# 19 slices of an up-projection's weights kept on chip, and a chunk order of 4, 4, 4, 2, 2 tiles

## The chip, the cores and the metric

The kernel runs on the 8 cores of one Trainium2 chip, each core on its own 2048 x 1024 sequence of the batch of 8, with all weights. A core has five engines that run their own instruction lists and meet at semaphores: TensorE (PE) multiplies, VectorE (DVE) scans and reduces, ScalarE (ACT) evaluates functions and copies, GpSimd (POOL) does elementwise work, SyncE (SP) issues most transfers. The metric is the device time in microseconds of the slowest core, median of several runs.

## The reference

For each of the 8 sequences (2048 tokens of 1024 features), with LN a layer norm without weights:

```
u      = LN(x)
delta  = softplus(u @ Wd.T + bd)                        # 2048 x 1024
a_pos  = softplus(a_log) + 1e-4                         # 1024 x 16
state  = exp(-delta * a_pos) * state + delta * b_param * u     # 16 states per feature, token by token
y      = sum of the 16 states
x1     = x + LN(y @ Wo.T + bo)
v      = LN(x1)
gate   = silu(bitlinear(v, w_gate));  up = bitlinear(v, w_up)      # 1024 -> 4096
out    = x1 + LN(bitlinear(gate * up, w_down))                     # 4096 -> 1024
```

bitlinear quantizes its input per token to 8-bit integers (scale 127 / max|x|) and its weight to -1, 0, 1 by round(w / mean|w|), clipped. The mean is over the whole matrix: a weight's ternary values can't be made before all of it has been summed.

## The kernel before

A tile is 128 tokens, 16 in all. The attention part goes in chunks of 256 or 512 tokens (CHUNK, line 29: 2, 4, 4, 4, 2 tiles), the feed-forward part tile by tile.

**Stage A of a chunk.** VectorE takes the statistics of each tile of x (lane a), POOL normalizes it, TensorE turns it (line 375), ScalarE copies it to `s_uT` (541). Then come eight groups of the projection to delta, one for each 128 features: eight matmuls (388), four ScalarE steps for the softplus (554 to 559), POOL's sum of two terms (875), and when all eight are there POOL's product of delta and u (882).

**Scans.** A chunk has 128 of them: 8 groups of features by 16 states. For each, ScalarE makes the decay exp(-a delta) (571), POOL the product with b (893), VectorE runs the scan over the chunk's tokens (725), starting from `s_state`, which POOL copies from the previous chunk's last column (902). TensorE adds each four scans by four matmuls with the identity (401); after 16 ScalarE copies y out (580). All 5 chunks make 640 scans.

**Stage C of a tile.** TensorE projects y by Wo (421), then two layer norms and the first quantization (lines 731 to 765 and 905 to 924), the turn of the integers (433) and their copy (598).

**Feed-forward of a tile.** 16 groups of eight matmuls for gate and up (457), silu (632), their product (800), maximum and scale (804 to 817), four turns (476), eight groups for down (492), the last layer norm, and a store that adds to x1 already in `out`. TensorE's list has gate and up of tile t + 1 ahead of down of tile t.

**Weights.** Each matrix is 32 slices of 128 x 1024 f32 (512 KB). Every slice is loaded twice into a ring of five (`stg`, 311). The first time (P1) either ScalarE (607) or VectorE (773) sums |w|; after all 32, TensorE adds over partitions (443) and VectorE makes the scale (783 to 786). The second time (P2) POOL scales and rounds by adding a magic constant (933) and ScalarE takes the sign (618), into `s_tg` and `s_tu` for gate and up and through `s_tq` to DRAM for down, from where down's ternary values are read back for each tile (329). The order of P1 and P2 steps is PSEQ.

**The order on each engine** is fixed by a string per engine (ORDER_SP and so on): a letter names a lane (a first norm, b delta, s scans, p weights, c, d, e stage C, g feed-forward, ...), a number repeats it. SP's list is in order too: a load that waits for a buffer holds up all behind it. `s_uT` and `s_dl` have two buffers of 512 tokens, one for even and one for odd chunks; STAGES is the order in which chunks use `s_x`, `s_t0` and the square weight buffer `s_w`.

Of the kernel before, what the change touches and what calls it, by code (L numbers as in the profile page):

```python
# [28 lines left out]
CHUNK = (2, 4, 4, 4, 2)  # L29
# [75 lines left out]
WSEQ = [("A", 0)] + [e for e in STAGES[2:] if e != ("C", NQ - 1)]  # L105
W_OF = {e: i for i, e in enumerate(WSEQ)}
W_OF["A", 1] = 0
W_OF["C", NQ - 1] = W_OF["C", NQ - 2]
# [38 lines left out]
def build_nc():  # L147
# [23 lines left out]
    with ExitStack() as es:  # L171
# [80 lines left out]


# [589 lines left out]
        def _(h):  # L843
# [82 lines left out]
            def weights():  # L926
                for i, (what, wi, j) in enumerate(PSEQ):
# [3 lines left out]
                    if j == 0:  # L931
                        h.wait_ge(v_m, 2 * wi + 2)
# [81 lines left out]
```

## Time and profile before

| | us |
|---|---|
| median of 3 runs | 1390.74 (1386.77 to 1419.63) |
| profiled execution | 1389.46 |
| its span, core 3, the slowest | 1387.9 (the eight: 1376.5 to 1387.9) |
| busy in the span: TensorE, VectorE, ScalarE, POOL | 1027.6, 1017.7, 893.7, 797.0 |
| DMA | 223.94 MB, 218.38 MB of it read from HBM |

Busy is the time in which an engine executes at least one instruction; it says nothing of which wait sets the end, since the stretches of the program have different limits. The windows below cut the span at landmarks of the program, so that the fullest engine of each stretch can be seen; the groups by shape give what one instruction takes. A granted clock of 1.0 is 2.4 GHz, 0.5 is 1.2 GHz.

### The profile page before, as it was taken

The numbers are of one execution on the slowest core, as the hardware profiler recorded it, in microseconds if no ns is written. First come the engines' busy times: TensorE is split into PE (matmuls) and PEld (weight loads), VectorE is DVE, ScalarE is ACT, GpSimd is POOL, SyncE is SP. The second block draws the span as 40 slices with busy tenths as digits, with TensorE's granted clock in tenths as the row PEclk, the third lists the DMA queues.
The fourth block names the chain that finished last, engine by engine and source line by source line (L and its number), as shares of the span: only waits on it lengthen the run. The fifth ranks groups of instructions, "written<-read, shape, count | busy, mean of one in ns | idle before, by whom it ended". The sixth has DMA issues, their size and how long they took to land.

```text
span 1387.9 us, 21088 instructions; the slowest of 8 cores (1376.5 to 1387.9 us)
## 1 busy us (share of the span) xinstructions
PE 1027.6 (74%) x5094; PEld 473.7 (34%) x5094; DVE 1017.7 (73%) x1262; ACT 893.7 (64%) x1346; POOL 797.0 (57%) x1244
## 2 busy tenths in 40 slices
PE   2253242262876435899999999998999999999995
PEld 1121110020333112343444444444544444444442
DVE  2687998776896758987888887898888878644230
ACT  2788768889789767489564645666855665622211
POOL 2767669999544999848545354654757544223001
PEclk9676565575899656999999999999999999999998
DMA  8677957879975996765325144551725324315434
GB/s 191 196 244 170 275 193 236 268 237 288 266 201 176 227 278 211 217 154 122 86 67 158 31 146 134 109 168 31 170 62 180 113 56 137 122 31 152 130 99 121
DMA packets 69386, 223.94 MB, mean 161 GB/s; under 512 B 7441, under 2 KB 11921, under 8 KB 69266
## 3 DMA queue, kind: packets, MB, share of 16 engines
q1 hardware_dynamic: 58642, 197.43, 44.8%
q0 software_dynamic: 10624, 25.17, 11.9%
q8 instruction: 43, 0.70, 0.2%
q14 instruction: 77, 0.63, 0.2%
HBM read 218.38 MB, written 20.97 MB: 172 GB/s over the span
## 4 chain that ended last, share of the span: by engine, by line
PE 28%; DVE 23%; issue 17%; POOL 13%; ACT 10%; DMA 7%; DVEq 1%; SPq 0%; POOLq 0%; ACTq 0%
DVE s_s L725 16%; PE p_gu L457 15%; PE p_dn L492 7%; POOL s_dun L893 6%; DMA s_td<-tdq 3%; POOL stg L933 3%; ACT p_ab L571 3%; PE p_y L401 2%; DVE s_qs L804 2%; ACT s_sg L632 1%; DVE s_h L800 1%; PE p_wo L421 1%; PE p_b L388 1%; DMA s_bprm<-bprm 1%; DVE s_bn L686 1%
## 5 line engine op out<-in xcount | busy, mean ns | idle before, releaser
L725 DVE TENSOR_TENSOR_SCAN s_s<-p_ab,s_state,s_dun 128x512 bf16<-128x512 f32 (+1 forms) x512 | 559.0, 1135 | 81.3 <-POOL s_dun L893 40.2
L571 ACT ACTIVATE p_ab<-s_dl,s_nega 128x512 f32<-128x512 bf16 (+1 forms) x640 | 379.0, 601 | 263.6 <-DVE s_s L725 256.2
L893 POOL TENSOR_SCALAR s_dun<-s_uT,s_bprm 128x512 f32<-128x512 bf16 (+1 forms) x640 | 387.8, 622 | 264.3 <-DVE s_s L725 260.5
L401 PE MATMUL p_y<-s_s,s_ident 128*128 128x512 bf16 (+1 forms) x640 | 170.9, 400 | 223.8 <-DVE s_s L725 216.9
L492 PE MATMUL p_dn<-s_td,s_h 128*128 128x512 fp8e4 x1024 | 235.5, 383 | 13.6 <-DMA s_td<-tdq 10.4
L457 PE MATMUL p_gu<-s_tg,s_q1T 128*128 128x512 fp8e4 x1024 | 236.1, 386 | 4.7 <-ACT s_t L555 2.1
L457 PE MATMUL p_gu<-s_tu,s_q1T 128*128 128x512 fp8e4 x1024 | 231.7, 379 | 7.7 <-ACT s_sg L632 4.2
L401 PEld LDWEIGHTS p_y<-s_s,s_ident 128*128 128x128 bf16 x640 | 62.0, 107 | 319.4 <-issue 285.0
L800 DVE TENSOR_TENSOR s_h<-s_sg,p_gu 128x512 bf16<-128x512 bf16 x128 | 86.6, 678 | 94.6 <-PE p_gu L457 84.5
L457 PEld LDWEIGHTS p_gu<-s_tg,s_q1T 128*128 128x128 bf16 x1024 | 101.3, 99 | 130.7 <-issue 17.5
L492 PEld LDWEIGHTS p_dn<-s_td,s_h 128*128 128x128 bf16 x1024 | 98.8, 99 | 133.8 <-issue 27.2
L457 PEld LDWEIGHTS p_gu<-s_tu,s_q1T 128*128 128x128 bf16 x1024 | 98.7, 98 | 130.2 <-issue 17.7
L850 POOL TENSOR_SCALAR s_ve<-s_mv 128x1 f32<-128x1 f32 x64 | 15.7, 245 | 186.6 <-DVE s_mv L689 167.2
L933 POOL TENSOR_SCALAR stg<-stg,s_wsc,s_const 128x1024 f32<-128x1024 f32 x96 | 115.1, 1201 | 1.8 <-DMA stg<-wus 0.9
L632 ACT ACTIVATE s_sg<-p_gu,s_r1g 128x512 bf16<-128x512 f32 x128 | 79.4, 688 | 42.8 <-PE p_gu L457 42.5
L725 DVE TENSOR_TENSOR_SCAN s_s<-p_ab,s_dun 128x256 bf16<-128x256 f32 x128 | 81.4, 676 | 27.1 <-ACT p_ab L571 16.4
L804 DVE TENSOR_REDUCE s_qs<-s_h 128x1 f32<-128x2048 bf16 x32 | 73.1, 2284 | 3.1
L388 PE MATMUL p_b<-s_uT,s_w 128*128 128x512 bf16 (+1 forms) x320 | 66.3, 362 | 11.5 <-ACT s_uT L541 5.7
L640 ACT ACTIVATE s_h<-p_t 128x1024 bf16<-128x1024 int16 x64 | 61.6, 1018 | 17.3 <-PE p_t L476 17.3
L421 PE MATMUL p_wo<-s_w,s_dl 128*128 128x512 bf16 x256 | 67.3, 410 | 6.8 <-ACT s_t L590 2.6
L902 POOL COPY s_state<-s_s 128x4 bf16<-128x4 bf16 x128 | 25.2, 197 | 66.6 <-DVE s_s L725 66.0
L773 DVE TENSOR_REDUCE s_acc<-stg 128x1 f32<-128x1024 f32 x48 | 57.4, 1198 | 8.2 <-DMA stg<-wgs 7.3
(77 smaller groups left out, 1064.3 us busy)
## 6 DMA issues: line engine op xcount, KB each, us to landing
s_td<-tdq SPq DMA_DIRECT2D x128, 512.0 KB, 4.8
stg<-wgs SPq DMA_DIRECT2D x64, 512.0 KB, 5.5
stg<-wus SPq DMA_DIRECT2D x64, 512.0 KB, 5.4
stg<-wdns SPq DMA_DIRECT2D x64, 512.0 KB, 6.2
s_x<-x SPq DMA_DIRECT2D x32, 512.0 KB, 6.3
s_w<-wdT POOLq DMA_DIRECT2D x4, 2048.0 KB, 21.1
s_w<-woT POOLq DMA_DIRECT2D x4, 2048.0 KB, 20.8
out<-s_x SPq DMA_DIRECT2D x16, 512.0 KB, 6.8
```

The costliest lines, as they stand in the source:

```text
L388: i = h.matmul(p_b[ec % 2][:, 0:LEN[q]], s_w[:, kc, ec * 128:(ec + 1) * 128], s_uT[:, q % 2, kc, 0:LEN[q]], start=(kc == 0), stop=(kc == K ...
L401: i = h.matmul(p_y[:, 0:ln], s_ident[:], s_s[:, (4 * u + n) % 12, 0:ln], start=(u % 4 == 0 and n == 0), stop=(u % 4 == 3 and n == 3))
L421: h.matmul(o, s_dl[:, q % 2, kc, c * 128:(c + 1) * 128], s_w[:, kc, half * 512:(half + 1) * 512], start=(kc == 0), stop=False)
L457: i = h.matmul(bank(j % 5), s_q1T[:, tc % NQT, kc, :], wt[:, 4 * grp + j % 4, kc * 512:(kc + 1) * 512], start=(kc == 0), stop=(kc == KC - 1))
L492: i = h.matmul(p_dn[:, half * 512:(half + 1) * 512], hs, s_td[:, n % 4, k4, half * 512:(half + 1) * 512], start=(kc == 0), stop=(kc == 31))
L571: h.activation(out=p_ab[:, k % 2, 0:LEN[q]], in_=s_dl[:, q % 2, dc, 0:LEN[q]], func=AF.Exp, scale=s_nega[:, k % 128:k % 128 + 1]).then_inc ...
L632: h.activation(out=s_sg[:, j, :], in_=bank(j), func=AF.Silu, scale=s_r1g[:, tc:tc + 1]).then_inc(a_si, 1)
L725: h.tensor_tensor_scan(s_s[:, k % 12, 0:LEN[q]], p_ab[:, k % 2, 0:LEN[q]], s_dun[:, DUN_AT[k]:DUN_AT[k] + LEN[q]], s_state[:, k % 128:k % ...
L800: h.tensor_tensor(hs[:, j * 512:(j + 1) * 512], s_sg[:, j, :], bank((4 + j) % 5), ALU.mult).then_inc(v_h, 1)
L804: step(h.tensor_reduce(qs[:, 4 + grp:5 + grp], hs, AX, ALU.max, apply_absolute_value=True))
L893: h.tensor_scalar(s_dun[:, DUN_AT[k]:DUN_AT[k] + LEN[q]], s_uT[:, q % 2, dc, 0:LEN[q]], s_bprm[:, k % 128:k % 128 + 1], 1.0, ALU.mult, ALU ...
L933: h.tensor_scalar(stg[:, i % NSTG, :], stg[:, i % NSTG, :], s_wsc[:, 2 * wi + 1:2 * wi + 2], magic_ap, ALU.mult, ALU.add).then_inc(g_mg, 1)
```

## The change

Chunks are now 4, 4, 4, 2, 2 tiles. Chunk q has a buffer BUF[q] and an offset OFF[q] in it; the two last chunks lie side by side in one buffer, and HAD[q] names the chunk that had the place before. STAGES is made from that: A 0, A 1, C 0, A 2, C 1, A 3, A 4, C 2, C 3, C 4, and the square weights are loaded once for each run of equal stages, 6 times instead of 8.

The first 19 slices of up are parked: in their P1 they go to places of their own, 15 in `s_tu` and `s_tg` where ternary values will stand later (a ternary slice takes a quarter of the room), 4 in `s_h`. VectorE sums them; in P2 POOL rounds them where they lie, without a second load. The P1 of down's first 19 slices is dealt out among the P2 of the parked ones. ScalarE sums three of four of the other slices instead of one of two. All order strings are new.

```diff
-CHUNK = (2, 4, 4, 4, 2)
+CHUNK = (4, 4, 4, 2, 2)
...
 ORDER_SP = (
-    "x3p11xp4xp3xp43op3op13xp19xp6xp5xp23xp3xp28qpqpqpqpqpqpqpqpqpqopqpqpqpxqpqpqpqpqpqopqpqpqpqxpqpqpqpq"
+    "x2p5xpxp4xp2xp6xp14xp100op4xpop4xopqpqpqpqpqpqpqpqpqpqpqpqxpqpqpqpqopqpqpqxpqxpqpqpqpqxpqpqpq2xq4xr2"
...
+BUF, OFF, HAD = [], [], []
 for _q in range(NQ):
+    _b, _o = (BUF[-1], OFF[-1] + LEN[_q - 1]) if _q else (0, 0)
+    if _o + LEN[_q] > 512:
+        _b, _o = 1 - _b, 0
+    HAD.append(max([j for j in range(_q) if BUF[j] == _b and OFF[j] < _o + LEN[_q] and _o < OFF[j] + LEN[j]],
+                   default=None))
...
-PSEQ = [("P1", wi, j) for wi in range(2) for j in range(NSL)]
-for _h in range(2):
-    PSEQ += [("P2", wi, 16 * _h + j) for wi in range(2) for j in range(16)]
-PSEQ += [("P1", 2, j) for j in range(NSL)]
+PARK = 19
+PSEQ = [("P1", 0, j) for j in range(NSL)]
+PSEQ += [("P1", 1, j) for j in range(PARK, NSL)] + [("P1", 1, j) for j in range(PARK)]
+for _j in range(PARK):
+    PSEQ += [("P2", 1, _j), ("P1", 2, _j)]
+PSEQ += [("P2", 0, j) for j in range(NSL)] + [("P2", 1, j) for j in range(PARK, NSL)]
+PSEQ += [("P1", 2, j) for j in range(PARK, NSL)]
 PSEQ += [("P2", 2, j) for j in range(NSL)]

+def parked(wi, j):
+    return wi == 1 and j < PARK
+
 def on_act(wi, j):
-    return j % 2 == 0
+    return j % 4 != 3 and not parked(wi, j)
...
+        def park(j):
+            if j < 15:
+                return (s_tu, s_tg)[(j + 1) // 8][:, (j + 1) % 8, :].bitcast(F32)
+            return s_h[:, j - 15, :].bitcast(F32)
...
             def slices():
                 for i, (what, wi, j) in enumerate(PSEQ):
-                    if i >= NSTG:
+                    if parked(wi, j):
+                        if what == "P2":
+                            continue
+                        if j >= 15:
+                            h.wait_ge(v_bo2, 1)
+                            h.wait_ge(v_ap, 2)
+                        h.dma_start(out=park(j), in_=d_w[wi][j]).then_inc(d_pk[j], 16)
+                        yield
+                        continue
...
-                    if q >= 2:
-                        h.wait_ge(g_dun, 128 * (q - 1))
-                        h.wait_ge(t_b, 8 * (q - 1))
-                    h.activation(out=s_uT[:, q % 2, :, c * 128:(c + 1) * 128],
+                    if HAD[q] is not None:
+                        h.wait_ge(g_dun, 128 * (HAD[q] + 1))
+                        h.wait_ge(t_b, 8 * (HAD[q] + 1))
+                    h.activation(out=s_uT[:, BUF[q], :, OFF[q] + c * 128:OFF[q] + (c + 1) * 128],
...
                     if not on_act(wi, j):
-                        h.wait_ge(d_stg[i % NSTG], 16 * (i // NSTG + 1))
-                        h.tensor_reduce(s_acc[:, 32 * wi + j:32 * wi + j + 1], stg[:, i % NSTG, :], AX, ALU.add,
+                        if parked(wi, j):
+                            h.wait_ge(d_pk[j], 16)
+                        else:
+                            h.wait_ge(d_stg[RING[i] % NSTG], 16 * (RING[i] // NSTG + 1))
+                        h.tensor_reduce(s_acc[:, 32 * wi + j:32 * wi + j + 1], slice_of(i), AX, ALU.add,
```

The start on ScalarE. Before: two turned tiles are copied, and eight groups of 256 columns follow at once (one is shown) up to the first two exps.

```order
L541 ACTIVATE s_uT<-p_lnT 128x8x128 x2
L554 ACTIVATE s_t<-p_b,s_bd 128x256
L555 ACTIVATE s_t<-p_b,s_bd 128x256
L557 ACTIVATE s_t<-s_t 128x256
L559 ACTIVATE s_t<-s_t 128x256
...
L571 ACTIVATE p_ab<-s_dl,s_nega 128x256 x2
L607 ACTIVATE stg,s_acc<-stg 128x1024 x2
```

The change, same place on ScalarE (line 655 sums a slice of weights, 589 copies a turned tile, 602 to 607 are the projection's steps):

```order
L589 ACTIVATE s_uT<-p_lnT 128x8x128 x2
L655 ACTIVATE stg,s_acc<-stg 128x1024 x5
L589 ACTIVATE s_uT<-p_lnT 128x8x128
L655 ACTIVATE stg,s_acc<-stg 128x1024
L589 ACTIVATE s_uT<-p_lnT 128x8x128
L655 ACTIVATE stg,s_acc<-stg 128x1024 x2
L602 ACTIVATE s_t<-p_b,s_bd 128x512
L603 ACTIVATE s_t<-p_b,s_bd 128x512
L605 ACTIVATE s_t<-s_t 128x512
L607 ACTIVATE s_t<-s_t 128x512
```

Four tiles are copied and eight slices summed ahead of the first group, and the groups are 512 columns wide; six more sums, two exps and a copy lie between the eight groups.

The weight loads on SP. Before, from gate's last first-time slices on:

```order
L311 DMA stg<-wgs 128x1024 x9
L311 DMA stg<-wus 128x1024 x32
L311 DMA stg<-wgs 128x1024 x2
L336 DMA out<-s_x 128x1024
L311 DMA stg<-wgs 128x1024 x3
L336 DMA out<-s_x 128x1024
L311 DMA stg<-wgs 128x1024 x11
```

The change, same place on SP (line 347 loads a parked slice):

```order
L359 DMA stg<-wgs 128x1024 x9
L359 DMA stg<-wus 128x1024 x5
L336 DMA s_x<-x 128x1024
L359 DMA stg<-wus 128x1024 x8
L347 DMA s_tu<-wus 128x1024 x7
L347 DMA s_tg<-wus 128x1024 x8
L347 DMA s_h<-wus 128x1024 x4
L359 DMA stg<-wdns 128x1024 x19
L359 DMA stg<-wgs 128x1024 x32
L359 DMA stg<-wus 128x1024 x13
```

Up's first load is 13 slices through the ring and 19 to places of their own; down's first loads follow directly, and the reload of up is 13 slices.

The end on TensorE. Before, what follows tile 15's output projection (the last scan's sums are further up):

```order
L476 MATMUL p_t<-s_ident,s_h 128x128 x16
L492 MATMUL p_dn<-s_td,s_h 128x512 x32
L433 MATMUL p_q1T<-s_ident,s_q 128x128 x8
L492 MATMUL p_dn<-s_td,s_h 128x512 x32
L457 MATMUL p_gu<-s_tg,s_q1T 128x512 x32
```

The change, from the last sums over states (449; 469 and 471 are the output projection of tile 14, 540 is down, 481 the turn of tile 14):

```order
L449 MATMUL p_y<-s_s,s_ident 128x256 x4
L524 MATMUL p_t<-s_ident,s_h 128x128 x8
L469 MATMUL p_wo<-s_w,s_dl 128x512 x8
L471 MATMUL p_wo<-s_bo,s_onesb 128x512
L469 MATMUL p_wo<-s_w,s_dl 128x512 x8
L471 MATMUL p_wo<-s_bo,s_onesb 128x512
L524 MATMUL p_t<-s_ident,s_h 128x128 x8
L540 MATMUL p_dn<-s_td,s_h 128x512 x64
L481 MATMUL p_q1T<-s_ident,s_q 128x128 x8
```

Between the output projection of tile 14 and its turn TensorE's list has one down projection of 64 matmuls; gate and up of tile 13 (128 matmuls), which stood after the last sums before, now stand ahead of them.

## Rows read from the trace of the kernel before

**Rows 1.** Windows: stretch, length, busy us (instructions) of each engine, clock, DMA share, GB/s.

```profile
0.00:47.20 47.20, 13.04 (x88) 9.27 (x88) 11.69 (x20) 20.20 (x47) 16.00 (x28) 0.96 0.67 151
47.20:209.40 162.20, 64.05 (x268) 28.72 (x268) 139.56 (x193) 124.98 (x249) 116.53 (x226) 0.63 0.78 230
209.40:352.80 143.40, 53.42 (x173) 17.85 (x174) 105.81 (x106) 127.02 (x152) 135.39 (x172) 0.56 0.82 257
352.80:455.10 102.30, 74.93 (x342) 32.15 (x340) 84.07 (x88) 84.74 (x131) 47.63 (x68) 0.90 0.75 209
455.10:542.30 87.20, 37.27 (x129) 13.88 (x130) 65.64 (x74) 65.79 (x81) 83.10 (x106) 0.64 0.85 249
542.30:728.50 186.20, 170.27 (x836) 76.41 (x835) 153.92 (x169) 125.84 (x180) 121.87 (x182) 0.97 0.53 134
728.50:1012.70 284.20, 269.38 (x1408) 128.09 (x1406) 243.85 (x281) 180.57 (x259) 152.31 (x249) 0.99 0.44 117
1012.70:1205.50 192.80, 183.23 (x1013) 90.80 (x1012) 156.74 (x247) 121.86 (x203) 94.89 (x175) 1.00 0.36 106
1205.50:1374.70 169.20, 162.01 (x845) 76.48 (x843) 54.96 (x89) 41.59 (x50) 26.12 (x38) 0.99 0.40 120
```

**Rows 2.** Timeline: start, length, engine, line, operation, count, idle before it and its releaser.

```profile
47.16 1.27 DVE L725 TENSOR_TENSOR_SCAN s_s<-p_ab,s_dun 128x256 bf16<-128x256 f32 x2 [8.03 <-POOL s_dun L893]
209.44 1.19 POOL L933 TENSOR_SCALAR stg<-stg,s_wsc,s_const 128x1024 f32<-128x1024 f32 x1
541.19 1.13 ACT L618 ACTIVATE s_tq<-stg,s_const 128x1024 fp8e4<-128x1024 f32 x1
```

**Rows 3.** Timeline of the start: third tile's statistics, last of the first eight projection groups.

```profile
35.97 0.69 DVE L686 BATCH_NORM_STATS2 s_bn<-s_x 128x6 f32<-128x512 f32 x1 [2.20 <-DMA s_x<-x]
42.52 0.42 ACT L559 ACTIVATE s_t<-s_t 128x256 f32<-128x256 f32 x1
```

**Rows 4.** Groups by line and shape: count, busy us, mean ns of one, idle before, releasers.

```profile
L725 DVE TENSOR_TENSOR_SCAN s_s<-p_ab,s_state,s_dun 128x512 bf16<-128x512 f32 x384 | 469.4, 1267 | 71.0 <-POOL s_dun L893 38.9 <-ACT p_ab L571 30.4 <-issue 0.3
L725 DVE TENSOR_TENSOR_SCAN s_s<-p_ab,s_state,s_dun 128x256 bf16<-128x256 f32 x128 | 89.6, 738 | 10.3 <-ACT p_ab L571 5.6 <-POOL s_dun L893 1.4 <-issue 0.5
L725 DVE TENSOR_TENSOR_SCAN s_s<-p_ab,s_dun 128x256 bf16<-128x256 f32 x128 | 81.4, 676 | 27.1 <-ACT p_ab L571 16.4 <-POOL s_dun L893 10.7
L893 POOL TENSOR_SCALAR s_dun<-s_uT,s_bprm 128x512 f32<-128x512 bf16 x384 | 266.2, 705 | 164.6 <-DVE s_s L725 163.7 <-issue 0.5
L893 POOL TENSOR_SCALAR s_dun<-s_uT,s_bprm 128x256 f32<-128x256 bf16 x256 | 121.7, 499 | 99.7 <-DVE s_s L725 96.8 <-issue 0.5 <-POOL s_uT L882 0.2
L571 ACT ACTIVATE p_ab<-s_dl,s_nega 128x512 f32<-128x512 bf16 x384 | 260.1, 685 | 173.9 <-DVE s_s L725 170.9 <-issue 0.2
L571 ACT ACTIVATE p_ab<-s_dl,s_nega 128x256 f32<-128x256 bf16 x256 | 118.9, 473 | 89.6 <-DVE s_s L725 85.3
L773 DVE TENSOR_REDUCE s_acc<-stg 128x1 f32<-128x1024 f32 x48 | 57.4, 1198 | 8.2 <-DMA stg<-wgs 7.3 <-DMA stg<-wdns 0.9
L607 ACT ACTIVATE stg<-stg 128x1024 f32<-128x1024 f32 x48 | 50.0, 1043 | 1.5 <-DMA stg<-wgs 1.3 <-DMA stg<-wdns 0.2
L554 ACT ACTIVATE s_t<-p_b,s_bd 128x512 f32<-128x512 f32 x24 | 16.1, 671 | 2.2 <-PE p_b L388 2.2
L557 ACT ACTIVATE s_t<-s_t 128x512 f32<-128x512 f32 x24 | 15.0, 623 | 0.0
L933 POOL TENSOR_SCALAR stg<-stg,s_wsc,s_const 128x1024 f32<-128x1024 f32 x96 | 115.1, 1201 | 1.8 <-DMA stg<-wus 0.9 <-DMA stg<-wdns 0.8
```

**Rows 5.** Windows: from the first weight slice's issue to the end of up's sums.

```profile
22.70:205.00 182.30, 75.85 (x350) 36.78 (x347) 142.41 (x197) 142.08 (x288) 124.87 (x237) 0.67 0.75 222
```

**Rows 6.** TensorE's timeline: 32 warm matmuls; tile 2 from output projection to turn.

```profile
376.12 7.07 PE L457 MATMUL p_gu<-s_tg,s_q1T 128*128 128x512 fp8e4 x32
474.67 0.38 PE L423 MATMUL p_wo<-s_bo,s_onesb 128*128 128x512 bf16 x1
492.36 1.01 PE L433 MATMUL p_q1T<-s_ident,s_q 128*128 128x128 bf16 x8 [11.32 <-DVE s_q L764]
```

More of the change, by code:

```diff
@@ L92, in spell @@
     return out
-STAGES = [("A", 0), ("A", 1)]
+BUF, OFF, HAD = [], [], []
 for _q in range(NQ):
+    _b, _o = (BUF[-1], OFF[-1] + LEN[_q - 1]) if _q else (0, 0)
[3 more added lines that the diff above has]
+                   default=None))
+    BUF.append(_b)
+    OFF.append(_o)
+STAGES = []
+_a = 0
+for _q in range(NQ):
+    while _a < NQ and (HAD[_a] is None or HAD[_a] < _q):
+        STAGES.append(("A", _a))
+        _a += 1
     STAGES.append(("C", _q))
-    if _q + 2 < NQ:
-        STAGES.append(("A", _q + 2))
 XSEQ = [(kind, FIRST[q] + c) for kind, q in STAGES for c in range(CHUNK[q])]
@@ L104 @@
 T0_OF = {e: i for i, e in enumerate(T0SEQ)}
[L105 to L108, printed above, removed]
-PSEQ = [("P1", wi, j) for wi in range(2) for j in range(NSL)]
-for _h in range(2):
-    PSEQ += [("P2", wi, 16 * _h + j) for wi in range(2) for j in range(16)]
-PSEQ += [("P1", 2, j) for j in range(NSL)]
+WSEQ = [e for i, e in enumerate(STAGES) if i == 0 or STAGES[i - 1][0] != e[0]]
+W_OF = {e: sum(w in STAGES[:i + 1] for w in WSEQ) - 1 for i, e in enumerate(STAGES)}
+PARK = 19
[5 more added lines that the diff above has]
+PSEQ += [("P1", 2, j) for j in range(PARK, NSL)]
 PSEQ += [("P2", 2, j) for j in range(NSL)]
+def parked(wi, j):
+    return wi == 1 and j < PARK
 def on_act(wi, j):
-    return j % 2 == 0
+    return j % 4 != 3 and not parked(wi, j)
+RLIST = [i for i, e in enumerate(PSEQ) if not parked(*e[1:])]
+RING = {i: r for r, i in enumerate(RLIST)}
+LAST = [max(i for i, e in enumerate(PSEQ) if e[:2] == ("P1", wi)) for wi in range(3)]
 N1A = [sum(e[0] == "P1" and on_act(*e[1:]) for e in PSEQ[:i]) for i in range(len(PSEQ) + 1)]
@@ L250, in build_nc, with slice_of @@
         negh_ap = s_const[:, 2:3]
+        def park(j):
+            if j < 15:
+                return (s_tu, s_tg)[(j + 1) // 8][:, (j + 1) % 8, :].bitcast(F32)
+            return s_h[:, j - 15, :].bitcast(F32)
+        def slice_of(i):
+            what, wi, j = PSEQ[i]
+            return park(j) if parked(wi, j) else stg[:, RING[i] % NSTG, :]
         d_cst, d_one, d_bor, d_bo2, d_o = SEM("d_cst"), SEM("d_one"), SEM("d_bor"), SEM("d_bo2"), SEM("d_o")
@@ L259, in build_nc @@
         d_stg = [SEM(f"d_stg{i}") for i in range(NSTG)]
+        d_pk = [SEM(f"d_pk{i}") for i in range(PARK)]
         d_tds = [SEM(f"d_tds{i}") for i in range(4)]
@@ L310, in slices @@
                             h.wait_ge(v_p1, N1V[n + 1])
[L311 removed]
+                    h.dma_start(out=stg[:, r % NSTG, :], in_=d_w[wi][j]).then_inc(d_stg[r % NSTG], 16)
                     yield
@@ L452, in gate_up @@
                     if tc == 0 and j == 0:
-                        h.wait_ge(a_sg, 32 * (grp + 1))
+                        h.wait_ge(a_sg, N2[max(PSEQ.index(("P2", w, 16 * grp + 15)) for w in range(2)) + 1])
                     bank_free(j % 5)
@@ L929, in weights @@
                         continue
-                    h.wait_ge(d_stg[i % NSTG], 16 * (i // NSTG + 1))
-                    if j == 0:
-                        h.wait_ge(v_m, 2 * wi + 2)
-                    h.tensor_scalar(stg[:, i % NSTG, :], stg[:, i % NSTG, :], s_wsc[:, 2 * wi + 1:2 * wi + 2],
+                    if not parked(wi, j):
+                        h.wait_ge(d_stg[RING[i] % NSTG], 16 * (RING[i] // NSTG + 1))
+                    h.wait_ge(v_m, 2 * wi + 2)
+                    h.tensor_scalar(slice_of(i), slice_of(i), s_wsc[:, 2 * wi + 1:2 * wi + 2],
                                     magic_ap, ALU.mult, ALU.add).then_inc(g_mg, 1)
```

89 lines of the change are left out of this document (45 added, 44 removed).

## The prediction, made before the changed kernel ran

> **What bounds the kernel now.** I read the windows first, cut where the program changes its work [rows 1]: first scan, first magic rounding of gate, first sum over down, last sums, last sign of down, then the scan chunks to the last scan and to the last matmul. The reader is to see two halves. Up to 542 us TensorE is busy 13 + 64 + 53 + 75 + 37 = 243 us of 542, and a different engine is full in each stretch: VectorE 139.6 of 162.2, POOL 135.4 of 143.4, VectorE and ScalarE 84 of 102.3, POOL 83.1 of 87.2. In this half the three weight matrices become ternary beside the scans, and no down projection can start before its last sign [rows 2]. From 542 us on TensorE is busy 170.3, 269.4, 183.2 and 162.0 of 186.2, 284.2, 192.8 and 169.2 us, 94% overall; VectorE has 554.5 us in the first three of these (663.2 us), 84%. So the time is the length of the weight half, plus what TensorE has left at its end. The timeline gives the landmarks [rows 2]: first scan at 47.2 us, last sign ending at 542.3. Then the groups by shape for the durations [rows 4].
>
> The profiled execution took 1389.46 us, 1.6 more than its span of 1387.9, and lies 1.3 below the median 1390.74. After the last matmul 13.2 us of span remain (1387.9 - 1374.7); they are the last tile's normalization and store, which don't change.
>
> **The change, part by part.** I count in the scans done when a landmark is reached, since every engine's order interleaves them. The last sign of down comes after 297 scans (128 of 256 columns, 169 of 512) before, and after 202 of 512 in the change.
>
> *Start.* The first chunk has four tiles instead of two. Its loads are issued in the same place, so the third tile's statistics begin at 35.97 [rows 3], the fourth's 1.6 later, and with POOL's normalization, turn and copy (the first tiles took some 7 us for it) the fourth is in place near 44.7. ScalarE's order now has two sums of |w| first, then the eight projection groups with six sums, two exps and a copy between them. A group of 512 columns is 2 x 0.67 + 2 x 0.62 = 2.6 us, a sum 1.04 + 0.19, the reading of its accumulator: 8 x 2.6 + 8 x 1.23 + 1.4 + 1.0 = 33 us, so 78. Before, the last group ended at 42.9 and the scan came 4.2 later; with products twice as wide and a few waits on slices I take 7: first scan at 85, 38 later than now. Bounds: 72 if the sums cost nothing (44.7 + 21 + 6), 100 if each of the eight sums waits two microseconds for its slice.
>
> *From first scan to last sign.* Now 495.1 us, in which VectorE is busy 395.1, ScalarE 402.5, POOL 382.7 (second to fifth of [rows 1]). The change takes away or adds:
> - VectorE: scans 81.4 + 169 x 1.222 = 287.9 become 202 x 1.222 = 246.9, so -41; 46 sums of |w| after the first scan become 34 (8 of gate, 4 + 19 of up, 8 of down, less the 5 ahead of it), 12 x 1.196 = -14; four tile statistics fewer, about 1.5 each, -6. 334 remain.
> - ScalarE: exps 128 x 0.464 + 169 x 0.677 = 173.9 become 136.8, -37; 16 projection groups become 8, -21; three sums fewer (nine moved here from VectorE, but 14 instead of 2 lie before the first scan), -4; eight copies and turns of about 1 us, -8. 333 remain.
> - POOL: products 128 x 0.475 + 167 x 0.693 = 176.5 become 138.6, -38; twelve delta instructions, three normalizations and 24 state copies fewer, about -24. 321 remain. The 96 magic roundings (1.2 us each) and 96 signs stay.
> The three shares are 0.844, 0.827, 0.838; at the same density the stretch is 0.836 x 495.1 = 414 us. The last sign then ends at 85 + 414 = 499, 43 earlier.
>
> *The loads.* 19 reloads of 0.52 MB vanish, and two of eight 2 MB loads of the square matrices. I cost this at nothing: over the whole run POOL waited 1.8 us ahead of the rounding [rows 4], so the loads are hidden by the engines' own work. If that cover is gone in the start, see the rivals. The parked sums and roundings read another place with the same shapes. The new waits (a parked sum on its own load, both short chunks on the scans of chunk 1) come late: up's slices are issued in one burst behind the ring, and tiles 12 to 15 are copied after 316 scans while chunk 1's products end at 256. The slices standing in the hidden state's place wait only for first steps done near 25 us.
>
> *From last sign to last scan.* Work is moved here: 438 scans instead of 343. TensorE was busy 622.9 of 663.2. A warm 512-column matmul is 7.07 / 32 = 0.22 us [rows 6]. Sums over states: 215 wide and 128 narrow become 182 and 256, +31 wide ones; projection groups 8 wide and 8 narrow become 8 and 16, +32; two more output tiles, +36; feed-forward, because the last scan now comes later in its row (18 groups of 8), +144. Together 243 x 0.22 = 53.8, so 676.7, and at 94% 720 us. VectorE gets 33 fewer wide scans (-40.3), 128 more narrow ones (+89.6) and about ten more hidden products and statistics: 554.5 + 61 = 615, 85% of 720, so it gets no worse than now. I take 722. Last scan at 1221.
>
> *Tail.* TensorE's 162.0 us lose the same 144 matmuls and two turns, 32.7: 129.3, at the tail's density 135. But only one down projection (64 x 0.22 = 14.1 us) now covers the way of tile 14 from output projection to turn; tile 2 needed 17.3 us for it (475.05 to 492.36 [rows 6]), so about 4 more: 139. The sum: 85 + 414 + 722 + 139 + 13.2 = 1373 of span, 1375 of time, 15.7 under the median (1.1%).
>
> *The clock.* TensorE's granted clock was 0.56 between 209 and 353 us, where it was busy 53 of 143 us, and 0.90 between 353 and 455, busy 75 of 102 [rows 1]. The new order puts the first two tiles' gate and up, and the turns and projections about them, between scans 152 and 216, some 86 us of warm work in about 130, the denser kind; the sum above has it at 0.90. The Trainium skill, "TensorE: Matmul & The Clock Gate", Part 1, holds that the slow clock is the default and that only sustained activity lifts it; it speaks against this change, which leaves TensorE almost idle for 150 scans before these tiles. By the row the sum is 1375; by the rule, taken as holding through the stretch, it is the third rival.
>
> **Rivals.**
> 1. *Denser weights.* With down's sums dealt out among up's roundings, POOL, ScalarE and VectorE have similar work all along instead of taking turns. If the stretch reaches 88% of its fullest engine (334 / 0.88 = 379) the time is 1340. For it: POOL alone reached 94 and 95% in two of the four stretches. Against: where two engines are both near full (353 to 455), neither passes 83%.
> 2. *Moved, not removed.* The loads weren't waited for, and 95 scans go into the half where VectorE has 84%. If the weight half takes 0.86 of its time (426) and VectorE, at its present 84%, bounds the next part (615 / 0.836 = 736), it is 85 + 426 + 736 + 139 + 15 = 1401. For it: VectorE's list is about as long as TensorE's in the first 180 scans of that part.
> 3. *TensorE cold.* At a clock of 0.5 the 86 us become 172 where 130 are to be had: +42, time 1417. It decides from a clock below 86 / 130 = 0.66. For it the 0.56 and 0.64 in two stretches; against it the 0.90 in the one that held the same tiles.
> 4. *Transfers bind the start.* All 64 slices of gate and up, with six tiles of x, must land before up's mean: 36.7 MB from 22.7 us to scan 47. VectorE's list gets there at 85 + (47 x 1.222 + 27 x 1.196) / 0.86 = 189 us, 0.86 being its share in the stretch after the first scan [rows 1]; that asks for 221 GB/s. 222 flow in that time now at a DMA share of 0.75 [rows 5], 257 at 0.82 between 209 and 353. At the 151 of the first 47 us the mean comes at 266, +77, time 1452; half of that gap makes 1413. It decides below 221.
>
> **Numbers.** Chances: the forecast (1360 to 1392) 0.41, denser 0.27 (1325 to 1360), moved 0.16 (1392 to 1415), cold 0.06, transfers 0.10 (1395 to 1452). A measurement of this kernel tells about 2% from no change, 1363 to 1418. Faster: all of the second case and 0.05 of the first, 0.32; slower: most of the last and half of the cold one, 0.12; within: 0.56. The range 1337 to 1415 leaves out a third of the denser case (0.09) and the slow ends of the last two (0.11); within it the start's bounds (13 less, 15 more) fit.
>
> **What would show it.** First scan at 72 to 100 us; up's mean near 200, with no long wait of VectorE on slices; last sign near 499 after 202 scans; the first down projection some 15 scans behind it; TensorE at 94% from there, at a clock over 0.95; last scan near 1221, and then a wait of a few us ahead of tile 14's turn. Wrong if the first scan comes after 100, if VectorE is over 90% busy in the second half, or if TensorE is below 90% there.

## The result, and the profile after

The changed kernel took 0.9747 of the time of the kernel before (95% interval 0.9707 to 0.9787): three of its runs took 1351.21, 1351.36 and 1355.40 us beside three of 1385.83 to 1390.74 before; runs in which some cores ran at a lower clock (1390.07 and 1422.18 here, 1419.63 before) are left out of every ratio and time from here on. The profiled execution has a span of 1349.8 us. The forecast was 1375, so the change gave more than twice what I had predicted.

Windows of the change, core 3, cut at first scan, up's mean (first rounding), last sign, scans 300, 384 and 512, last scan, last matmul; columns as in [rows 1]:

```profile
0.00:82.00 82.00, 25.01 (x112) 11.38 (x112) 21.26 (x35) 46.12 (x79) 29.73 (x44) 0.93 0.86 234
82.00:171.80 89.80, 40.10 (x132) 14.58 (x132) 86.41 (x82) 69.83 (x118) 65.16 (x91) 0.67 0.96 291
171.80:460.30 288.50, 146.78 (x570) 55.11 (x570) 242.75 (x258) 259.32 (x343) 258.76 (x337) 0.68 0.74 227
460.30:663.90 203.60, 185.20 (x918) 84.91 (x918) 168.57 (x182) 139.75 (x197) 115.93 (x176) 0.96 0.44 114
663.90:824.40 160.50, 136.46 (x728) 65.76 (x727) 143.87 (x163) 113.45 (x181) 104.51 (x173) 0.97 0.40 108
824.40:1012.70 188.30, 181.92 (x995) 91.27 (x994) 151.54 (x239) 119.93 (x210) 113.01 (x229) 1.00 0.46 126
1012.70:1196.80 184.10, 175.00 (x954) 86.35 (x953) 145.38 (x220) 120.09 (x203) 81.80 (x159) 1.00 0.32 91
1196.80:1336.80 140.00, 130.69 (x694) 61.62 (x690) 46.25 (x78) 34.85 (x41) 22.77 (x33) 0.99 0.42 124
```

Its timeline at the landmarks of [rows 2]:

```profile
81.98 1.22 DVE L773 TENSOR_TENSOR_SCAN s_s<-p_ab,s_dun 128x512 bf16<-128x512 f32 x1 [6.72 <-POOL s_dun L944]
171.79 1.19 POOL L984 TENSOR_SCALAR s_tu<-s_tu,s_wsc,s_const 128x1024 f32<-128x1024 f32 x1
459.21 1.13 ACT L666 ACTIVATE s_tq<-stg,s_const 128x1024 fp8e4<-128x1024 f32 x1
```

| part | before | forecast | measured |
|---|---|---|---|
| start to first scan | 47.2 | 85 | 82.0 |
| first scan to last sign | 495.1 | 414 | 378.3 |
| last sign to last scan | 663.2 | 722 | 736.5 |
| last scan to last matmul | 169.2 | 139 | 140.0 |
| end | 13.2 | 13.2 | 13.0 |

The second row is 36 us short of the forecast and the third 14.5 over it. The work in the second row was sized well: VectorE 329, ScalarE 329, POOL 324 us where I had 334, 333, 321. It was done at a mean share of these three engines of 0.865 (327.4 of 378.3) where before it was 0.795 (393.4 of 495.1). The scans of the second row by shape (window from first scan to last sign), first the kernel before (its 128 narrow ones, of 256 columns, are all ahead of the last sign and stand in [rows 4]), then the change:

```profile
L725 DVE TENSOR_TENSOR_SCAN s_s<-p_ab,s_state,s_dun 128x512 bf16<-128x512 f32 x169 | 208.2, 1270 | 43.6 <-POOL s_dun L893 32.2 <-ACT p_ab L571 10.4
```

```profile
L773 DVE TENSOR_TENSOR_SCAN s_s<-p_ab,s_dun 128x512 bf16<-128x512 f32 x128 | 150.2, 1212 | 24.5 <-ACT p_ab L619 11.4 <-POOL s_dun L944 10.4 <-PE p_y L449 2.1
L773 DVE TENSOR_TENSOR_SCAN s_s<-p_ab,s_state,s_dun 128x512 bf16<-128x512 f32 x74 | 91.6, 1271 | 16.5 <-POOL s_dun L944 8.3 <-POOL s_state L953 6.4 <-ACT p_ab L619 1.1
```

One instruction takes what it took before (1271 ns for 1270). What shrank is the waiting: without the wait ahead of the very first scan, which lies before the stretch (8.03 us before, 6.72 in the change), VectorE is idle 62.7 us ahead of these scans in the kernel before (43.6 + 27.1 - 8.0) and 34.3 in the change, of 100.0 and 49.1 us in all. The roundings had nothing to give: POOL is idle 8.0 us ahead of the 77 that still need a load, where it was 1.8 us for all 96. The experiments ask what made the stretch denser, and what the third row lost.

### The profile page after: what moved, and what is told of

Read it like the earlier page. It is cut to its first block, busy times and chain, and to the rows that moved or that the text cites. A ratio compares the mean times of both kernels' runs of the same rounds, so it can differ in the third digit from the quotient of the medians.

```text
span 1349.8 us, 21119 instructions; the slowest of 8 cores (1340.0 to 1349.8 us)
## 1 busy us (share of the span) xinstructions
PE 1022.3 (76%) x5094; PEld 472.0 (35%) x5094; DVE 1007.6 (75%) x1253; ACT 904.7 (67%) x1368; POOL 797.2 (59%) x1242
## 4 chain that ended last, share of the span: by engine, by line
DVE 24%; PE 22%; issue 18%; ACT 13%; POOL 11%; DMA 9%; DVEq 1%; POOLq 0%; ACTq 0%; SPq 0%
DVE s_s L773 15%; PE p_gu L505 13%; POOL s_dun L944 5%; PE p_dn L540 5%; ACT p_ab L619 5%; DMA s_w<-wdT 3%; POOL stg L984 2%; DVE s_qs L855 2%; DMA s_td<-tdq 2%; PE p_b L436 2%; ACT stg L655 2%; ACT s_sg L680 1%; DVE s_h L851 1%; DVE s_bn L734 1%; PE p_y L449 1%
## 5 line engine op out<-in xcount | busy, mean ns | idle before, releaser
L773 DVE TENSOR_TENSOR_SCAN s_s<-p_ab,s_state,s_dun 128x512 bf16<-128x512 f32 (+1 forms) x512 | 491.4, 1002 | 67.5 <-ACT p_ab L619 34.1
L505 PE MATMUL p_gu<-s_tu,s_q1T 128*128 128x512 fp8e4 x1024 | 235.2, 382 | 16.9 <-ACT s_sg L680 10.9
L540 PE MATMUL p_dn<-s_td,s_h 128*128 128x512 fp8e4 x1024 | 232.5, 381 | 10.2 <-ACT s_t L638 5.9
L773 DVE TENSOR_TENSOR_SCAN s_s<-p_ab,s_dun 128x512 bf16<-128x512 f32 x128 | 150.1, 1211 | 25.1 <-ACT p_ab L619 11.9
L984 POOL TENSOR_SCALAR stg<-stg,s_wsc,s_const 128x1024 f32<-128x1024 f32 x77 | 93.9, 1222 | 8.7 <-DMA stg<-wdns 6.9
L436 PE MATMUL p_b<-s_uT,s_w 128*128 128x512 bf16 (+1 forms) x320 | 72.5, 382 | 10.8 <-ACT s_t L603 7.8
L655 ACT ACTIVATE stg<-stg 128x1024 f32<-128x1024 f32 x57 | 59.5, 1044 | 13.9 <-DMA stg<-wgs 9.5
L469 PE MATMUL p_wo<-s_w,s_dl 128*128 128x512 bf16 x256 | 64.6, 398 | 5.0 <-ACT s_dl L628 1.9
L926 POOL TENSOR_TENSOR s_dl<-s_t 128x512 bf16<-128x512 f32 (+1 forms) x40 | 42.0, 1051 | 36.5 <-ACT s_t L607 30.6
```

What stands on the lines that cost most here:

```text
L436: i = h.matmul(p_b[ec % 2][:, 0:LEN[q]], s_w[:, kc, ec * 128:(ec + 1) * 128], s_uT[:, BUF[q], kc, OFF[q]:OFF[q] + LEN[q]], start=(kc == 0) ...
L505: i = h.matmul(bank(j % 5), s_q1T[:, tc % NQT, kc, :], wt[:, 4 * grp + j % 4, kc * 512:(kc + 1) * 512], start=(kc == 0), stop=(kc == KC - 1))
L540: i = h.matmul(p_dn[:, half * 512:(half + 1) * 512], hs, s_td[:, n % 4, k4, half * 512:(half + 1) * 512], start=(kc == 0), stop=(kc == 31))
L655: h.activation(out=slice_of(i), in_=slice_of(i), func=AF.Abs, accum_out=s_acc[:, 32 * wi + j:32 * wi + j + 1]).then_inc(a_p1, 1)
L773: h.tensor_tensor_scan(s_s[:, k % 12, 0:LEN[q]], p_ab[:, k % 2, 0:LEN[q]], s_dun[:, DUN_AT[k]:DUN_AT[k] + LEN[q]], s_state[:, k % 128:k % ...
L984: h.tensor_scalar(slice_of(i), slice_of(i), s_wsc[:, 2 * wi + 1:2 * wi + 2], magic_ap, ALU.mult, ALU.add).then_inc(g_mg, 1)
```

## Experiments

The order in which an engine takes its steps stands in the five strings. Where an experiment changes sizes or the sequence of the slices its strings had to be written anew, letters moved earlier or later while each lane keeps its own sequence; so I first rewrote those of both kernels and changed nothing else (e2, e3, and once more in e4, e10); e4, e3 and e10 are what the others are compared with. Two writings for one program differed by 13 us (e2, e4) and 6 us (e3, e10); less than that says nothing of a cause. "Share" is the mean of VectorE, ScalarE and POOL from up's mean to the last sign; "VectorE" its share from first scan to up's mean, both worked out from the windows.

Windows, landmarks and shares are of core 3. The eight cores of a run differ by 7 to 19 us of span, and core 3 is the shortest in e6 (1291.5 of 1291.5 to 1307.1), so where it matters the median of the eight cores is given too.

| run | time | ratio to before, 95% | up's mean | last sign | VectorE | share |
|---|---|---|---|---|---|---|
| before | 1387 | 1 | 209.4 | 542.3 | 0.86 | 0.80 |
| the change | 1351 | 0.9747, 0.9707 to 0.9787 | 171.8 | 460.3 | 0.96 | 0.88 |
| e1 reload | 1367 | 0.9841, 0.9822 to 0.9861 | 172.4 | 472.9 | 0.96 | 0.84 |
| e2 before, strings | 1352 | 0.9742, 0.9723 to 0.9761 | 174.0 | 512.8 | 0.83 | 0.82 |
| e4 before, strings | 1340 | 0.9662, 0.9636 to 0.9688 | 175.4 | 506.7 | 0.83 | 0.82 |
| e5 old chunks, new slices | 1343 | 0.9689, 0.9667 to 0.9711 | 172.0 | 491.3 | 0.83 | 0.86 |
| e6 new chunks, old slices | 1309 | 0.9442, 0.9422 to 0.9462 | 162.6 | 466.6 | 0.94 | 0.87 |
| e11 sums behind | 1316 | 0.9483, 0.9470 to 0.9495 | 170.2 | 472.1 | 0.95 | 0.87 |
| e3 change, strings | 1301 | 0.9374, 0.9353 to 0.9395 | 161.2 | 449.5 | 0.98 | 0.92 |
| e10 change, strings | 1295 | 0.9311, 0.9263 to 0.9359 | 163.4 | 454.1 | 0.97 | 0.92 |
| e8 chunks 4, 2, 4, 4, 2 | 1368 | 0.9841, 0.9783 to 0.9900 | 160.5 | 469.6 | 0.96 | 0.87 |
| e9 chunks 2, 2, 4, 4, 4 | 1351 | 0.9716, 0.9658 to 0.9774 | 165.9 | 506.2 | 0.79 | 0.86 |
| e7 light VectorE | 1344 | 0.9690, 0.9658 to 0.9723 | 172.2 | 460.0 | | |

**e1: the vanished loads put back.**

```
+ if what == "P1" and wi == 2 and j < PARK:
+     for jj in ([0, 1, 2] if j == 0 else [j + 2] if j + 2 < PARK else []):
+         h.wait_ge(v_p1, N1V[PSEQ.index(("P1", 1, jj)) + 1])
+         h.dma_start(out=park(jj), in_=d_w[1][jj]).then_inc(d_pk[jj], 16)
...
+ if parked(wi, j):
+     h.wait_ge(d_pk[j], 32)
```

> The change with the 19 loads put back: each parked slice of up is loaded a second time into its own place, after its sum and ahead of its rounding, which waits for that load; nothing else differs. My ledger costed the 19 vanished loads at nothing, because POOL hardly waits ahead of the rounding: by it the time stays at the change's 1351 (within 5 us). Rival, the loads are what the change gained: between 241 and 341 us of the change the DMA share is 0.85 at 258 GB/s, so 19 x 0.52 = 10 MB more would cost up to 10 / 0.258 = 39 us there, time up to 1390, with POOL waiting on loads of slices in that stretch.

Neither size came. The last sign moved by 12.6 us (11.9 by the median core), and one row of VectorE's timeline has nearly all of it:

```profile
187.38 1.22 DVE L828 TENSOR_REDUCE s_acc<-stg 128x1 f32<-128x1024 f32 x1 [12.22 <-DMA stg<-wdns]
```

This is VectorE's first sum over down, of down's fourth slice. Its load was issued behind six of the 19 reloads, and the scans stand behind it on VectorE; POOL, where I had looked for cover, waits 6.7 us ahead of its roundings, no longer than the 8.0 of the change. From the first scan to up's mean the DMA share is 0.98, so there is no room for the six: 3.1 MB at the 296 GB/s of that stretch are 11 us, an estimate that nearly covers the wait. The 13 later reloads cost under 1 us. So in these strings the loads saved are worth one wait. In e6, whose strings were made for 19 loads more, they cost nothing that can be told from e11, which saves them.

**e2 and e3: only the strings rewritten.** The beginning of POOL's string in e3:

```
-    "a4babab4ab3s4bs2bsvsbs2bsvbs2bs2vsbsas3vs3vs4vs3bs2vs3vbs2bs2vbsbs2bsvbswsb2sbsvbsb2sb2s3vps3vpsps2p"
+    "a4ba2b8s8bsas3bs2vbvsbs3bs3vs4vs2as3vsvsvs3bs2bsbsvsbsvbsbsbs3bvbvs2pspvs3ps2ps3vspsps2ps2psvbs2bs2p"
```

> The kernel before with nothing changed but the five strings of letters that deal the steps of each engine's lanes out: same chunks, same loads, same sequence of slices, no parking. Theory 'order': what made the change's weight stretch shorter than my ledger (378 instead of 414 us) is how the steps are dealt out, so the old chunks do it too: the stretch from first scan to last sign falls from 495 towards 395 / 0.87 = 454 us and the time to 1345 or lower. Theory 'content' (the chunks, and the sums of down dealt among the roundings of up, are what evens the engines): the old sequence keeps rounding on POOL and sums on VectorE and ScalarE apart, POOL stays full in two stretches and VectorE and ScalarE in one, and no order mends that: 1370 to 1390.

> The change with nothing changed but the five strings. Theory 'order': the 15 us by which the part from last sign to last scan was longer than my ledger (737 instead of 722) lie in the order too, where VectorE is 90% and TensorE 85% busy between 664 and 824 us; dealt out otherwise TensorE keeps its 94% or more there: 1335 or lower. Theory 'VectorE bounds': its scans and hidden products between 300 and 384 scans are what the stretch takes, in any order: 1345 to 1355.

e2 did what neither theory said: 1352 us with a stretch hardly denser (465 us). Up's mean comes at 174 instead of 209, with the slices flowing at a DMA share of 0.92 where it was 0.78 [rows 1], fewer scans (283 for 297) lie ahead of the last sign, and the tail is 11 us shorter. In e3, with 210 scans ahead of the last sign instead of 202, the stretch from scan 300 to 384 stays as it was (158.5 us for 160.5), as "VectorE bounds" had it, and the parts around it shrink by 24 and 24 us (some 16 of the first 24, at 2 us a scan, because eight scans fewer are left), so that the time is the one that "order" had:

```profile
449.50:629.20 179.70, 173.49 (x854) 80.26 (x853) 159.75 (x175) 128.11 (x184) 108.21 (x162) 0.97 0.42 117
629.20:787.70 158.50, 147.55 (x832) 74.86 (x830) 148.43 (x165) 118.43 (x191) 111.17 (x181) 0.99 0.47 127
787.70:1135.80 348.10, 344.54 (x1896) 174.26 (x1893) 295.29 (x463) 235.40 (x406) 195.26 (x383) 1.00 0.39 110
```

So both kernels had about as much to win in their strings (47 us from before to e4, 56 from the change to e10), and, as far as the care taken with both can be called equal, the change isn't faster because its strings are better: between e4 and e3 or e10 lie 39 and 45 us, between before and change 36.

**e4, e5, e6: the two halves of the change apart.** e5 takes the change's slices with the chunks of before, e6 the other way round:

```
e5  CHUNK = (2, 4, 4, 4, 2)
e6  PARK = 0
    PSEQ = [("P1", wi, j) for wi in range(2) for j in range(NSL)]
    ...
    PSEQ += [("P1", 2, j) for j in range(NSL)]
    on_act: return j % 2 == 0
```

> The kernel before, again with nothing but its five strings rewritten, this time carried on until rewriting gave nothing more: the control for the next two. The first rewriting took the time from 1388 to 1352 without making the weight stretch denser (VectorE 373 of 465 us, 0.80, as before) - it moved 14 scans behind the last sign and filled TensorE there to 97%. Theory 'sequence' and theory 'chunks' (next runs) both expect the density of the stretch to stay at 0.79 to 0.82 and the time at 1340 to 1350; theory 'order' expects a further rise of the density to 0.85 and 1335 or lower.

> Half of the change: chunks of 2, 4, 4, 4, 2 tiles as before, but the slices as in the change (19 of up parked, down's sums dealt among up's roundings, sums three to one between ScalarE and VectorE), strings written for it with the same care as in the run before it. Theory 'sequence': the dealing out of sums among roundings is what makes the weight stretch dense: its engines at 0.86, the stretch near 440 us instead of 465, the time 2% below the re-ordered kernel before (1320). Theory 'chunks': nothing, density 0.80 to 0.82 and within 0.5% of it (1340 to 1352).

> The other half: chunks of 4, 4, 4, 2, 2 tiles as in the change, with the slices as before (nothing parked, 19 loads more, sums of down after all roundings of gate and up, sums alternating), strings written with the same care. Theory 'chunks' (a scan of 512 columns asks for less of every engine per column, and fewer lie before the last sign): density 0.86, time 1320 to 1330, 2% below the re-ordered kernel before and near the re-ordered change (1302) plus the 13 us that the reloads cost. Theory 'sequence': density 0.80 to 0.82, no gain over the re-ordered kernel before (1340 to 1352).

Windows from up's mean to the last sign, of e4, e5 and e6 in turn:

```profile
175.40:506.70 331.30, 168.38 (x678) 69.77 (x679) 265.48 (x280) 278.14 (x376) 274.71 (x359) 0.73 0.79 242
```

```profile
172.00:491.30 319.30, 170.87 (x672) 68.84 (x673) 256.08 (x269) 285.30 (x394) 278.14 (x366) 0.71 0.75 218
```

```profile
162.60:466.60 304.00, 148.32 (x594) 59.17 (x595) 262.10 (x273) 262.19 (x343) 266.75 (x355) 0.69 0.82 259
```

The new chunks take 27 us off this stretch (25 by the median core) and 31 off the time; the new slices take 12 off the stretch, at a share of 0.86 for 0.82, and nothing off the time: with old chunks the part behind the last sign took 828 us for 813 up to the last matmul, and why it gave back all 15 is open. "Chunks" was the better theory, and larger than its own figure.

**e11: the sums of down behind the roundings, nothing loaded twice.**

```
-for _j in range(PARK):
-    PSEQ += [("P2", 1, _j), ("P1", 2, _j)]
+PSEQ += [("P2", 1, j) for j in range(PARK)]
...
-PSEQ += [("P1", 2, j) for j in range(PARK, NSL)]
+PSEQ += [("P1", 2, j) for j in range(NSL)]
```

> The change with one thing undone: the 19 slices of up stay parked between sum and rounding, so no load comes back, but all of down's sums stand behind all roundings of gate and up instead of 19 of them among up's; strings written for it with the same care as for the re-ordered change (1295 and 1302) and for the new chunks with the old slices (1309). The first rival of my prediction named the dealing out of these sums as what makes the weight stretch dense. Theory 'dealing': most of the 7 to 14 us between those kernels is lost, and the part from up's mean to the last sign has its three engines at 0.87, as there: 1305 to 1312. Theory 'loads': what the slices brought is the 19 loads saved (the kernel that put them back into the change lost 12 us in one wait of VectorE for down's first slices), so this one keeps it: 1293 to 1302, share 0.91.

The share is back at 0.87, as "dealing" had it and "loads" had not (0.87 to 0.88 on the eight cores, 0.91 to 0.92 in e3 and e10), and the stretch takes 302 us for 288 (300 for 289 by the median core). The time lies 15 and 21 us above e3 and e10, little more than two writings of strings differ by, and e11 has one writing:

```profile
170.20:472.10 301.90, 155.83 (x602) 61.46 (x602) 251.72 (x261) 269.17 (x356) 265.07 (x352) 0.70 0.77 232
```

Parking without the dealing out is worth nothing (1316 against the 1309 of e6, which parks nothing). With the new chunks the slices' half as a whole is worth 8 and 14 us (e6 to e3 and e10), which is about what two writings differ by. By the share it is the dealing out of down's sums that brings it; whether those sums could stand among up's roundings just as well with nothing parked and strings made for it, was not run.

**e8 and e9: where the narrow scans lie.** Only `CHUNK` and the strings differ from the change: (4, 2, 4, 4, 2) and (2, 2, 4, 4, 4).

> The change with chunks of 4, 2, 4, 4, 2 tiles, same slices, strings written for it: the first chunk wide as in the change, scans 128 to 255 narrow, and these lie in the weight stretch. So far the mean busy share of VectorE, ScalarE and POOL from first scan to last sign was 0.80 and 0.81 with the old chunks, 0.83 with old chunks and new slices, 0.86 and 0.90 with the new chunks. Theory 'width' (each scan costs the three engines a hand-over to each other that a narrow one doesn't fill): 0.84 or less here, and the loss after scan 128, not before it. Theory 'first chunk' (what counts is that four tiles are projected ahead of the first scan, so that fewer projections and less waiting lie in the stretch): 0.86 or more. Either way the time lies above the re-ordered change (1302), 1340 to 1375, since scans cost more per column when narrow (0.64 against 1.22 us for half the columns) and 128 more of all are wide elsewhere.

> The change with chunks of 2, 2, 4, 4, 4 tiles, same slices, strings written for it: scans 0 to 255 narrow, all wide behind. Theory 'width': the lowest share in the weight stretch so far from its first scan on, 0.80 or less, and it stretches to 440 us or more. Theory 'first chunk': about the share of the old chunks with new slices, 0.83. Time 1325 to 1365: first scan near 47, but 256 narrow scans in the weight half instead of 128.

Over the whole stretch the shares are 0.842 and 0.834, the second as "first chunk" had it, though the stretch of e9 takes the 440 us or more (457) of "width". e8 alone decides nothing (0.847 ahead of scan 128, 0.837 behind it). e9 does, in its windows for scans 0 to 127, 128 to 255, and the wide ones up to the last sign:

```profile
49.70:220.00 170.30, 61.77 (x297) 32.77 (x298) 126.81 (x183) 148.19 (x299) 127.87 (x238) 0.63 0.84 258
220.00:344.00 124.00, 41.71 (x168) 19.09 (x168) 94.01 (x137) 108.40 (x190) 121.67 (x212) 0.56 0.63 191
344.00:506.20 162.20, 104.23 (x473) 46.71 (x474) 147.62 (x167) 135.04 (x180) 133.10 (x184) 0.83 0.75 220
```

The same narrow scans run at 0.79 first and at 0.87 later, where POOL has roundings to fill its time (121.7 of 124 us), and the wide ones behind them at 0.85. So "width" as such falls; what counts is which scans lie ahead of up's mean, when there is nothing to round. The share of VectorE there parts all kernels in two, on every core: 0.79 to 0.87 with a first chunk of two tiles, 0.91 to 0.98 with four. Four wide tiles are also projected before the first scan, and no run here has the one without the other, so the two can't be told apart by the share alone; the waits ahead of the scans speak for the width. VectorE's scans from first scan to up's mean, in e4 and in e3 (count, busy, mean ns, idle before; those of the kernel before, all 128 ahead of its mean, are in [rows 4]):

```profile
L727 DVE TENSOR_TENSOR_SCAN s_s<-p_ab,s_dun 128x256 bf16<-128x256 f32 x114 | 73.0, 677 | 20.3 <-POOL s_dun L895 10.4 <-ACT p_ab L573 9.5 <-issue 0.2
```

```profile
L774 DVE TENSOR_TENSOR_SCAN s_s<-p_ab,s_dun 128x512 bf16<-128x512 f32 x47 | 54.3, 1204 | 4.2 <-POOL s_dun L945 3.3 <-POOL s_state L954 0.6 <-ACT p_ab L620 0.4
```

The wait ahead of the first scan lies before the stretch again (8.03 us before, 5.27 in e4, 2.83 in e3). Without it a narrow scan waits 0.15 us before and 0.13 in e4 for ScalarE's exp or POOL's product, a wide one, with twice the columns, 0.03 in e3. Over all cores and strings it is 0.11 to 0.20 us for narrow ones and 0.03 to 0.12 for wide ones (up to 0.07 without e6).

**e7: less work on VectorE.**

```
+ part = hs[:, 0:512] if tc in (4, 5, 6) else hs
- step(h.tensor_reduce(qs[:, 4 + grp:5 + grp], hs, AX, ALU.max, apply_absolute_value=True))
+ step(h.tensor_reduce(qs[:, 4 + grp:5 + grp], part, AX, ALU.max, apply_absolute_value=True))
```

> The change with its own strings, where the maximum over the hidden state of tiles 4, 5 and 6 reads 512 of its 2048 columns (three quarters of that maximum are left out): six instructions of 2.29 us on VectorE shrink to about 0.65, 9.8 us less between 625 and 830 us, where VectorE is 90% and TensorE 85% busy. Theory 'VectorE bounds this part' (the reason why it took 15 us more than my ledger): scan 384 comes 7 to 10 us earlier than at 824 and the time is 1341 to 1344. Theory 'order' (each waits for the other in the order that the strings give): 0 to 4 us earlier, 1347 to 1351.

Scan 384 starts at 814.4 instead of 824.4, and by the median core it comes 8.5 us sooner after the last sign: nearly all of the 9.6 that were taken away (six instructions of 2.29 us that now take 0.69). This core's span is 8.6 us shorter, and the time, 1344, is the theory's upper figure. VectorE bounds this part in the change's order; its window from scan 300 on:

```profile
659.80:814.40 154.60, 136.01 (x738) 66.85 (x737) 137.83 (x163) 115.06 (x184) 104.14 (x173) 0.98 0.42 112
```

**e10: the version that beats both.**

> The change with its five strings rewritten once more, carried on from the re-ordered change (1302): a version meant to beat both. In that run the part from last sign to last scan had TensorE at 97%, so what is left is the weight half (0.90 of its engines) and the tail. Theory 'order': a few us more, 1293 to 1302. If TensorE's 97% and VectorE's 94% between scans 300 and 384 are the floor: 1300 to 1305.

1295 us, 7% under the kernel before and 4.5% under the change (0.9311 / 0.9747 = 0.955). It lies in the range of "order". From last sign to last scan TensorE is busy 659 of 672 us. The stretch from scan 300 to 384 is no shorter than in the change, 169.5 us for 160.5, but TensorE is busy 161.2 of it where it was 136.5: another order puts TensorE's work beside VectorE's there.

## Why the prediction was wrong

*The step that failed* is "at the same density the stretch is 0.836 x 495.1 = 414 us". The work was right, the density wasn't, in two places.

Up to up's mean I had, in the fourth rival, VectorE's list of 89.7 us at a share of 0.86, 104 us. The list was right (86.4); the share was 0.96, so 90. The 0.86 came from a stretch of narrow scans [rows 1], and there 19.1 of VectorE's 22.6 idle us are waits of these scans for their partners (the 27.1 of [rows 4] without the 8.0 ahead of the first scan [rows 2]); in the change they are 3.2 us. I had read a wait as if it were a property of the engine. With the three us of the start the mean came 17 us earlier than the 189 of that list (and 28 earlier than the 200 that I named as a sign).

From the mean to the last sign I had the rest of the 499, 310 us; it took 288.5. Here the dealing out of down's sums, my first rival, is one part (12 us of this stretch from e4 to e5, 14 from e11 to e3, 10 by the median core), and the chunks are the larger one (27 from e4 to e6, 31 from e5 to e3; some 9 of the 27 are less work, 263.7 us as the mean of the three engines for 272.8, which I had counted). That rival's 379 us for the stretch was met (378), by its mechanism and a larger one that it didn't have, so in part by luck; its time of 1340 was missed by the next step.

*Start* (85, measured 82) held. *Tail* (139, measured 140.0) held in its number and its work (TensorE 130.7 us for 129.3), but in part by luck: the wait of 4 us ahead of tile 14's turn didn't come. The turn starts at 1220.30, as the down projection ends. In its place TensorE waited elsewhere, 8.8 us in all for 6.7 before, 4.4 of them for down's ternary values.

*From last sign to last scan*: TensorE's 676.7 us of work were right (678.6), "it gets no worse than now" wasn't. I had averaged VectorE over the whole part (615 of 720). Its load lies at the front, where the scans are wide: 143.9 of 160.5 us between scans 300 and 384, with TensorE at 85% (24 of its 58 idle us of the whole part), and e7 shows that VectorE sets the time there. This is the second rival in one stretch only; with it the part took 14.5 us more.

*The loads* were not free, as I had them: put back into the change they cost 12.6 us (e1), by a wait on VectorE and not, as I had looked for it, on POOL: 1.8 us of waiting ahead of POOL's roundings said nothing of the sums, whose slices come through the same queue.

*The other rivals.* TensorE was not cold between scans 152 and 216:

```profile
341.00:478.30 137.30, 97.25 (x454) 42.90 (x455) 124.83 (x150) 114.80 (x147) 114.41 (x152) 0.85 0.81 246
```

The granted clock is 0.85 there, near the 0.90 of the sum. Earlier, from 152.8 to 289.3 us, it stood at the lower of its two levels throughout, with TensorE busy 45.0 of 136.5 us, which is not the "almost idle" that I had written:

```profile
152.80:289.30 136.50, 45.00 (x99) 11.26 (x100) 118.05 (x105) 122.48 (x173) 124.12 (x163) 0.50 0.68 197
```

That the slow clock is the default (the Trainium skill, "TensorE: Matmul & The Clock Gate", Part 1) agrees with this row, and with the means of 0.67 and 0.68 in the stretches ahead of the last sign. (The 0.93 of the first stretch says nothing: the trace has no clock record before 50 us, and the row counts that time as full.) Where TensorE's work was dense, no row shows that the clock cost time. Transfers didn't bind up's mean: 291 GB/s flowed up to it at a share of 0.96, where I had seen only the 222 of [rows 5], and VectorE's sums there waited 0.0 us for their slices. That row held the answer: 222 at a share of 0.75 makes 296 at a full one, an estimate that the 291 bears out.

So of the 23 us between the sum's 1373 and the span, -36 are density, +14.5 VectorE in the second part, -3 the start, and +1 the tail.

## What to carry to other kernels

When a change moves work between stretches, don't carry a stretch's busy share over: split it into work and waits, and ask whether the waits come along. Work that needs a late result (here the roundings, which need the mean) fills an engine only behind it, so ahead of it choose the largest tiles, and behind it mix the kinds of work rather than do one after the other. An order written by hand is a term of its own: rewriting it alone was worth as much as the whole change, so two contents are compared only with orders written with the same care for both.

## What the hardware showed that I had not expected

The 16 DMA engines moved 291 to 305 GB/s over 84 to 90 us (change and e3, up to the mean) at a share of 0.91 to 0.96, while three engines worked; 222 had seemed a good rate before. At such a share the place of a load in the queue decides what it costs: in e1 six reloads ahead of one slice, at a share of 0.98, delayed VectorE by 12.22 us, and the 13 later ones, in a stretch with a share of 0.77, together by under 1 us.
